# Graph attention layer on one core: the split of an addition, the order of one step, eleven gather places, and new shares of the last chapters

### Which function is being tuned?

```python
hl = x @ Wl.T + bl
hr = x @ Wr.T + br
s = (take(hl, src) + take(hr, dst)) * alpha          # alpha: edge_attr, [E, D]
s = where(s >= 0, s, 0.2 * s)
smax = segment_max(s, dst)
e = exp(s - take(smax, dst))
denom = segment_sum(e, dst)
msg = take(x, src) * (e / take(denom, dst))
x = layernorm(x + segment_sum(msg, dst))
```

### Which lines change?

On even steps from 8 on TensorE still adds the first left row; on odd steps VectorE adds all four (128x512). VectorE's order in a step becomes scan, scan, addition, z, multiply (v), message, from scan, scan, z, addition, message, multiply. TensorE transposes z and makes `ps_q` after the products into `ps_u`, no longer ahead of them. `SLOTS` goes from 10 to 11, which also lets GpSimd run a step further ahead (`lead`). At the end VectorE multiplies chapters 3 and 6 by the reciprocal itself and GpSimd the other five (before: VectorE 6, GpSimd 0 to 5); chapters 1 and 2 get their logarithms earlier, 5 and 6 only after the first normalisation has begun, and the seven chapters are interleaved anew on ScalarE.

```diff
-    SLOTS = 10
+    SLOTS = 11
-    SHARED = 6
+    OWN = (3, 6)
+    NEAR = [c for c in range(CH) if c not in OWN]
+    AFTER = {0: 3, 2: 4, 3: 5, 4: 6}
-    LOG = [STEPS - 10, STEPS - 7, STEPS - 4, STEPS - 1, STEPS - 1, STEPS, STEPS]
-    RECIP = [STEPS - 9, STEPS - 6, STEPS - 3, STEPS - 1, STEPS - 1, STEPS, STEPS]
+    LOG = [STEPS - 10, STEPS - 8, STEPS - 6, STEPS - 1, STEPS - 1]
+    RECIP = [STEPS - 9, STEPS - 7, STEPS - 5, STEPS - 1, STEPS - 1]
+        def added_by_pe(k):
+            return k >= AHEAD and k % 2 == 0
...
-            for c in range(SHARED):
+            for c in NEAR:
                 pool.wait_ge(recip_ok, c + 1)
+                if c > EARLY:
+                    pool.wait_ge(ratio_ok, c)
... TensorE, body(k): this block now stands behind the products into ps_u
-                if has(k):
-                    (four products into ps_q)
-                    pe.wait_ge(z_ok, k + 1)
-                    (four transposes of z into ps_z)
...
-                    if k + 3 >= AHEAD:
+                    if added_by_pe(k + 3):
                         pe.wait_ge(first_in[j], 16 * ((k + 3) // SLOTS + 1))
                         last = nc.tensor.matmul(ps_u[:, 0:D], ident[:, :], xg[:, j, 0, D:ROW],
                                                 start=False, stop=True, skip_group_check=True)
+                if has(k):
+                    (z_ok, msg_ok; four transposes of z into ps_z)
+                    (oh_ok; four products into ps_q)
... VectorE, body(k): the addition and v(k + 2) around z(k), message(k - 1) last
-                    V.tensor_tensor(z[:, k % 2, :], ps_sT[:, :], B[:, k % 3, :], ALU.subtract).then_inc(z_ok, 1)
                 if has(k + 2):
+                    elif not added_by_pe(k + 2):
+                        dve.wait_ge(first_in[j], 16 * ((k + 2) // SLOTS + 1))
+                        V.tensor_tensor(u_of(ps_u), u_of(ps_u), xg[:, j, :, D:ROW], ALU.add).then_inc(h_ok, 1)
+                if has(k):
+                    V.tensor_tensor(z[:, k % 2, :], ps_sT[:, :], B[:, k % 3, :], ALU.subtract).then_inc(z_ok, 1)
+                if has(k + 2):
+                    V.tensor_tensor(v[:, k % 2, :, :], u_of(ps_u), attr[:, j, :, :], ALU.mult).then_inc(v_ok, 1)
                 if has(k - 1):
                     V.tensor_tensor(ex[:, (k - 1) % 2, 1, :, :], u_of(ps_z),
                                     xg[:, (k - 1) % SLOTS, :, 0:D], ALU.mult).then_inc(msg_ok, 1)
-                if has(k + 2):
-                    V.tensor_tensor(v[:, k % 2, :, :], u_of(ps_u), attr[:, j, :, :], ALU.mult).then_inc(v_ok, 1)
... ScalarE, behind the loop
+            deviation(0)
+            act.wait_ge(kept, STEPS)
+            logarithm(5)
+            reciprocal(5)
+            deviation(1)
+            rows(0)
+            deviation(2)
+            rows(1)
+            logarithm(6)
+            reciprocal(6)
+            for c in range(3, CH):
+                deviation(c)
+                rows(c - 1)
+            rows(CH - 1)
...
-                if c + EARLY < CH:
-                    ratio(c + EARLY)
+                if c in AFTER:
+                    ratio(AFTER[c])
```

More of the change, by code:

```diff
@@ L207, in build_gnn_layer @@
         right_ps = sem("right_ps"); r_ok = sem("r_ok"); edge_set = sem("edge_set"); wT_ps = sem("wT_ps"); wT_sb = sem("wT_sb")
-        xT_ps = sem("xT_ps"); xT_sb = sem("xT_sb"); h_ps = sem("h_ps"); left_ok = sem("left_ok"); bias_ok = sem("bias_ok"); edge_ok = sem("edge_ok");
+        xT_ps = sem("xT_ps"); xT_sb = sem("xT_sb"); h_ps = sem("h_ps"); left_ok = sem("left_ok");
         rows_out = [sem(f"rows_out{i}") for i in range(QUADS)]; dv = sem("dv"); const_ok = sem("const_ok")
@@ L635, in body @@
                                                 right[:, bass.ds(ats[k + 3][i], 1), :].rearrange("p a d -> p (a d)"),
-                                                start=(i == 0 and k + 3 >= AHEAD), stop=(i == WIDE - 1 and k + 3 < AHEAD),
+                                                start=(i == 0 and k + 3 >= AHEAD), stop=(i == WIDE - 1 and not added_by_pe(k + 3)),
                                                 skip_group_check=True)
-                    if k + 3 >= AHEAD:
+                    if added_by_pe(k + 3):
                         pe.wait_ge(first_in[j], 16 * ((k + 3) // SLOTS + 1))
@@ L642, in body @@
                     last.then_inc(u_ps, 1)
+                if has(k):
+                    pe.wait_ge(z_ok, k + 1)
+                    if k == 0:
+                        pe.wait_ge(src_sb, 2)
+                    if k >= 1:
+                        pe.wait_ge(msg_ok, k)
+                    for i in range(WIDE):
+                        last = nc.tensor.transpose(ps_z[:, i * D:(i + 1) * D], z[:, k % 2, i * P:(i + 1) * P], ident[:, :])
+                    last.then_inc(z_ps, 1)
+                    j = k % EDGES
+                    if k >= 1:
+                        pe.wait_ge(oh_ok, k)
+                    for i in range(WIDE):
+                        last = nc.tensor.matmul(ps_q[:, i * P:(i + 1) * P], edge[:, j, i * P:(i + 1) * P], node[:, :],
+                                                start=(i == 0), stop=(i == WIDE - 1), skip_group_check=True)
+                    last.then_inc(q_ps, 1)
                 if has(k - 1):
@@ L842, in _ @@
                         ahead(a)
-                for c in range(CH):
+                for c in range(len(LOG)):
                     if LOG[c] == k:
@@ L849, in _, with deviation @@
                         reciprocal(c)
-            for c in range(CH):
+            def deviation(c):
                 act.wait_ge(var_ok, c + 1)
@@ L859, in _, with rows @@
                 nc.scalar.activation(rstd[:, c % 2, :], logs[:, c % 2, :], ACT.Exp, scale=-0.5).then_inc(rstd_ok, 1)
+            def rows(c):
                 act.wait_ge(rstd_ok, c + 1)
@@ L923, in ratio @@
                 cols = slice(c * CH * P, (c + 1) * CH * P)
-                if c < SHARED:
-                    dve.wait_ge(near_ok, 2 * c + 2)
+                if c in NEAR:
+                    dve.wait_ge(near_ok, 2 * NEAR.index(c) + 2)
                 else:
@@ L945, in body @@
                                          ALU.add, ALU.max).then_inc(B_ok, 1)
-                    dve.wait_ge(B_ok, k + 1)
-                    if k >= 2:
-                        dve.wait_ge(z_ps, k - 1)
-                    V.tensor_tensor(z[:, k % 2, :], ps_sT[:, :], B[:, k % 3, :], ALU.subtract).then_inc(z_ok, 1)
                 if has(k + 2):
@@ L958, in body @@
                             .then_inc(h_ok, 1)
+                if has(k):
+                    dve.wait_ge(B_ok, k + 1)
+                    if k >= 2:
+                        dve.wait_ge(z_ps, k - 1)
+                    V.tensor_tensor(z[:, k % 2, :], ps_sT[:, :], B[:, k % 3, :], ALU.subtract).then_inc(z_ok, 1)
+                if has(k + 2):
+                    j = (k + 2) % ATTRS
+                    dve.wait_ge(attr_in[j], 64 * ((k + 2) // ATTRS + 1))
+                    dve.wait_ge(h_ok, k + 3)
+                    if k >= 0:
+                        dve.wait_ge(sT_ps, k + 1)
+                    V.tensor_tensor(v[:, k % 2, :, :], u_of(ps_u), attr[:, j, :, :], ALU.mult).then_inc(v_ok, 1)
                 if k == STEPS:
@@ L984, in left @@
                     dve.wait_ge(b_in_s, 32)
-                    V.tensor_tensor(both[:, 0, :], bias[:, 0, :], bias[:, 1, :], ALU.add).then_inc(bias_ok, 1)
-                    dve.wait_ge(bias_ok, 1)
+                    chained(V.tensor_tensor(both[:, 0, :], bias[:, 0, :], bias[:, 1, :], ALU.add))
                 V.tensor_tensor(left_all[:, q * QUAD:q * QUAD + n, :], ps_left[q % 2][:, 0:n * D].rearrange("p (i d) -> p i d", i=n),
@@ L1095, in _ @@
             V.memset(stats[:, :, :], 0.0).then_inc(lines_ok, 1)
-            V.memset(B[:, 2, GE - 1:GE], -BIG).then_inc(edge_ok, 1)
+            chained(V.memset(B[:, 2, GE - 1:GE], -BIG))
             step = small[:, 14, 0:4]
@@ L1143, in _ @@
             sources(1)
-            dve.wait_ge(edge_ok, 1)
             for q in range(QUADS):
@@ L1163, in some @@
                 dve.wait_ge(shift_ok, c + 1)
+                if c == WHOLE:
+                    dve.wait_ge(yv_ok, WHOLE)
                 if c >= 2:
```

### What does the profiler show before the change?

One profiled execution on the slowest core, in us unless ns is written; L12 is line 12 of the kernel. 1 busy time (PEld: TensorE's weight loads), 2 busy tenths in 40 slices (PEclk: granted clock), 3 DMA queues, 4 the chain that ended last, 5 costly groups with the idle time before them and its releaser, 6 DMA issues. The chain is left out here.

```text
span 1125.1 us, 34930 instructions
## 1 busy us (share of the span) xinstructions
PE 1073.1 (95%) x9319; PEld 1015.8 (90%) x9423; DVE 1072.2 (95%) x1523; ACT 1000.9 (89%) x2609; POOL 826.9 (73%) x860
## 2 busy tenths in 40 slices
PE   6889999999999999999999999999999999999984
PEld 5889999999999999999999999999999999999873
DVE  7899999999999999999999999999999999999977
ACT  4469999999999999999999999999999999898996
POOL 5777777777777777777777777777777777777761
PEclk9899999999999999999999999999999999999998
DMA  9977776766666666666666666767666666666543
GB/s 228 300 202 208 188 189 190 191 190 188 186 190 190 188 190 189 189 189 190 191 186 190 188 188 192 190 184 188 189 186 184 191 185 187 187 186 186 137 115 114
DMA packets 230936, 211.45 MB, mean 188 GB/s; under 512 B 46375, under 2 KB 204286, under 8 KB 230660
## 3 DMA queue, kind: packets, MB, share of 16 engines
q0 software_dynamic: 39744, 107.86, 35.5%
q1 hardware_dynamic: 190442, 100.03, 32.2%
q10 hardware_dynamic: 565, 1.33, 0.4%
HBM read 198.43 MB, written 11.47 MB: 187 GB/s over the span
## 5 line engine op out<-in xcount | busy, mean ns | idle before, releaser
L439 POOL DMA_INDIRECT xg<-gather_rows,srcT x800 | 759.0, 949 | 245.8 <-issue 228.6
L653 PE MATMUL ps_w<-onehot,ex 128*128 128x128 f32 x3328 | 406.1, 275 | 2.6 <-ACT acc L808 2.5
L653 PEld LDWEIGHTS ps_w<-onehot,ex 128*128 128x128 f32 x3328 | 388.3, 192 | 3.9 <-issue 3.8
L939 DVE TENSOR_TENSOR_SCAN ps_F<-line,B,ps_sT 128x512 f32<-128x512 bf16 x208 | 265.5, 1277 | 1.4 <-issue 1.4
L944 DVE TENSOR_TENSOR_SCAN B<-line,ps_F 128x512 f32<-128x512 bf16 x208 | 253.8, 1220 | 7.2
L634 PE MATMUL ps_u<-right,onehotT 128*128 x1664 | 221.4, 276 | 5.2
L634 PEld LDWEIGHTS ps_u<-right,onehotT 128*128 128x128 f32 x1664 | 208.6, 192 | 18.8 <-issue 0.6
L804 ACT ACTIVATE acc<-ps_w 128x768 f32 x208 | 168.8, 811 | 23.6
L949 DVE TENSOR_TENSOR z<-ps_sT,B 128x512 f32<-128x512 f32 x208 | 143.7, 691 | 7.1
L965 DVE TENSOR_TENSOR ex<-ps_z,xg 128x512 f32<-128x512 f32 x208 | 141.3, 679 | 4.6 <-ACT ps_z L775 4.6
L973 DVE TENSOR_TENSOR v<-ps_u,attr 128x512 f32<-128x512 f32 x208 | 141.2, 679 | 0.3
(11 more groups left out here) (264 smaller groups left out, 1141.4 us busy)
## 6 DMA issues: line engine op xcount, KB each, us to landing
attr<-edge_attr_in SPq DMA_DIRECT2D x832, 64.0 KB
line<-step_lines SPq DMA_DIRECT2D x182, 128.0 KB
xg<-gather_rows,srcT POOLq DMA_INDIRECT x800
gather_rows<-acc SPq DMA_DIRECT2D x12, 512.0 KB, 6.5
line<-soon_lines SPq DMA_DIRECT2D x26, 128.0 KB
edge<-step_lines SPq DMA_DIRECT2D x182, 4.0 KB
acc<-x_in SPq DMA_DIRECT2D x6, 448.0 KB, 6.3
xg<-x_in SPq DMA_DIRECT2D x6, 448.0 KB, 6.4
```

What stands on the lines that cost most here:

```text
L439: pool.indirect_dma_start(out=xg[:, k % SLOTS, i, :], out_offset=None, in_=rows_dram, in_offset=bass.IndirectOffsetOnAxis(ap=srcT[:, k * W ...
L653: last = nc.tensor.matmul(columns, ex[:, (k - 1) % 2, c, i, :], onehot[:, (k - 1) % 3, i, :], start=(i == 0), stop=(i == WIDE - 1), skip_g ...
L939: V.tensor_tensor_scan(ps_F[:, :], line[:, k % LINES, 0:GE], ps_sT[:, :], B[:, (k - 1) % 3, GE - 1:GE], ALU.add, ALU.max).then_inc(F_ok, 1)
```

### What were the times without the change?

| what | us |
|---|---|
| median of three runs | 1127.26 (1125.07 to 1127.57) |
| profiled execution's own time; its span | 1126.94; 1125.1 |
| busy: TensorE, VectorE, ScalarE, GpSimd | 1073.1, 1072.2, 1000.9, 826.9 |
| 800 gathers on GpSimd, busy; idle before them for issue | 759.0; 228.6 |
| GpSimd's first and last gather from the table start | 61.34; 1064.93 |
| forward scans that follow one another start at | 702.72, 707.55, 712.38, 717.22 |
| forward scan of step 7; of the last step, 207 | 98.55; 1076.24 |
| addition 128x384; multiplications 128x512, mean of one | 0.557; 0.679 |
| VectorE's waits for gathers, 100 to 850; 850 to 1070 | 2.0; 5.7 |
| last message starts; last output transfer starts | 1083.69; 1121.31 |

### What happened to the run time?

The edit cost 1.6% of the run time.

The changed kernel takes 1144.49 us, median of 8 runs (1141.68 to 1146.30), against 1126.99 for the kernel before: a ratio of 1.0158, 95% interval 1.0145 to 1.0172. It is 17.5 us slower. The profiled execution took 1143.87 us with a span of 1142.0.

What follows compares the result with a forecast made beforehand. The prediction took the circle of z, transposes into ps_sT, scans and addition to bound the loop, no longer the gathers. 1127 + 14 (loop) - 3 (tail) gave about 1138 us; it predicted 1137, 8 in 10 between 1119 and 1144.

Steps and rivals of the forecast that it cites:

- the circle of z, transposes and scans: In the loop: z, transposes into ps_sT, forward scan, backward scan, addition, z; claimed to take 4.90 us, 5.02 on odd steps.
- The steady step: Loop step after the change: 1.31 + 1.14 + 0.48 + 1.97 us, or 4.90; odd steps 5.02, mean 4.96.
- The loop: Steps 7 to 207: 200 steps at a mean of 4.96 us make 992 us, 14 more than before.
- The first steps: Start to the forward scan of step 7: no term in the sum, so kept at the old 98.55 us.
- The tail: After the loop: no 3.09 us wait for GpSimd's chapter 3, two multiplications instead, first deviation earlier; 3 us less.
- The eleventh place: GpSimd's gathers: an eleventh place saves at most 1.4 us of early waits, off the path now.
- The strongest other way: Loop: scan's wait shorter than read, circle under 4.87 us, gathers bind again, about 1121 us; faster was given 0.29.

### Why the kernel got slower, and where the prediction was right or wrong

**The main cause.** The kernel took 1144.5 us in place of 1127.0 because its steady step went from 4.83 to 4.96 us (4.89 on even steps, 5.03 on odd ones), which made the loop 16.8 us longer; 4.2 us lost in the first steps and 4.1 gained in the tail nearly cancel. The step grew by two additive parts.

- The new order on VectorE, 0.06 us. z must end before TensorE may transpose into the only `ps_sT` bank, and the next forward scan needs those transposes: 1.98 us from z's start to the scan. The new order leaves about 1.8 us of VectorE's own work in that distance, z included, where the old one had 2.27. Put alone into the kernel before, it made every steady step 4.89. With half of the transposes left out of the changed kernel, the distance fell to 1.79 us and the mean step to 4.76. With both engines' orders undone in it the mean was 4.90 and the kernel took 1130.3 in place of 1144.5 us, some 4 us of that being the first steps.
- The alternate addition, 0.07 us: 128x512 in place of 128x384 on every second step costs VectorE 0.14 us there. With that undone alone, all steady steps took 4.89 and the kernel 1129.8 us. It isn't bound to the circle of z, transposes and scans: with the old orders the odd steps were longer by the same 0.14.

**Why 0.13 us a step made 17 and not 26 us.** The kernel before had a second limit: gathers at 5.02 us a step. From the forward scan of step 7 to the last it took 977.7 us, where 200 steps of 4.83 would be 966. Some 9.5 of these 12 us lie between steps 145 and 200, in steps of up to 6.06 us, where VectorE waits for gathers (7.7 us in 11 times from 100 to 1060 us); the rest lies in the last few steps. The changed kernel no longer waits for gathers in its loop, so the first 9 to 10 us of slowdown only replaced time already lost. That is also why the new order alone lengthened the loop by just 2.5 us, and the alternate addition with the old orders by 5.7, where both together cost 16.8. Undoing one of the two in the changed kernel gives the loop back 12.5 us (the addition) or 11.1 us (both orders): whichever comes second is paid nearly in full.

**The steady step (predicted 4.90 and 5.02 us, mean 4.96): right.** Measured 4.89, 5.03 and 4.96. The forecast added up the distance between the scans (1.31 us, measured 1.32), from there to the addition (1.14, measured 1.14), the short addition (0.48, measured 0.45) and the way from z's start through the transposes to the scan (1.97, measured 1.98). The wait of 0.09 us from the last transpose to the scan, there in an early step of the kernel before, was the same in the steady ones. The 2.27 and 1.81 us that the forecast gave as work between z and the scan are counted from z's start and so hold z too; the comparison with 1.97 is not touched by that. The direction and the mechanism of the loop followed from it.

**The loop (predicted 14 us more): a little small, 16.8 measured.** The forecast took 200 equal steps. Four of the last take 5.68, 5.53, 5.73 and 5.48 us, since ScalarE makes logarithms and reciprocals between them and the message waits for it up to 0.94 us. That is 2.6 us over 4 times 4.96. The kernel before had such steps too (5.35, 5.58 and 5.49 us), inside its 977.7 us; I carried them in its sum and left them out of the new one.

**The first steps (predicted unchanged): wrong, and the largest miss, 4.2 us.** The forecast put the time up to the forward scan of step 7 at the old 98.55 us, without giving a reason; it came at 102.78. This is the step of the prediction that failed. Both orders share it, and the new tail, the eleventh place and the alternate addition don't. From the loop's first scan to that of step 7 the kernel before took 36.1 us, the new VectorE order alone in it 38.0, the changed kernel with TensorE's order undone 38.3, with VectorE's undone 39.7, the changed kernel 40.1, and with both orders undone 36.1 again. Three things can be read.

- TensorE's order: in the changed kernel the transposes of the first z stand behind eight plus eight products and start at 71.08 in place of 66.98, and ScalarE, in order, holds back its copies for the rows ahead. With this order kept, VectorE's z put right behind its scans and TensorE at the upper level of its clock all through (granted clock 1.00 from 62 to 78 us), the third forward scan came 11.76 us behind the first, where the kernel before took 9.95: 1.8 us.
- VectorE's order: the first z starts 3.04 us behind the first forward scan in place of 2.58, since the addition now stands ahead of it: 0.46 us.
- TensorE's clock: in the changed kernel its mean is 0.72 from 66 to 72 us, between the levels of 0.50 and 1.00. With VectorE's order alone put back as it was, TensorE does the same up to the first z as in the kernel with z right behind the scans, but its clock was 0.58 from 66 to 70 us, four transposes took 1.01 in place of 0.63 us, and the third scan came at 13.13 in place of 11.76 us: about 1.4 us.

Together that is about 3.6 us, and the changed kernel's third scan came 13.56 us behind the first, 3.6 more than before.

The Trainium skill, page "TensorE: Matmul & The Clock Gate", Part 1, tells of two levels, 1.2 and 2.4 GHz, and that activity releases the throttle. The traces agree on the two levels: four transposes take 1.09 us at the lower one and 0.63 at the upper, and the clock is back at 1.00 once TensorE has worked on.

What makes the clock fall just there stays open. TensorE was idle for 2.06 us before the first z in both kernels of the last comparison, and the clock fell in one of them only. The kernel before had its own stretch at the lower level from 62 to 65 us, ahead of the first z, and TensorE then stood idle for only 0.43 us. Each kernel was profiled once, so how much of the 1.4 us another execution would lose isn't known; that part of the miss may be bad luck.

**The tail (predicted 3 us less): right, 4.1 measured.** From the last forward scan to the end it is 48.9 us in the kernel before and with the new VectorE order alone, and 44.4 to 44.8 in six kernels with the new tail (45.3 in the seventh, which leaves out half of the transposes). VectorE's wait of 3.09 us for GpSimd's share of chapter 3 is gone and the two multiplications cost 1.06 and 1.08. How this divides between VectorE's share and ScalarE's new sequence was not tested.

**The eleventh place (predicted at most 1.4 us, off the path): not tested alone, and nothing contradicts it.** GpSimd's last gather starts at 1074.70 in the changed kernel, and VectorE shows no wait for a gather between 100 and 1000 us there, nor in the kernel with both orders undone.

**The total.** 4.2 + 16.8 - 4.1 is 16.9 us between the profiled spans. The forecast of 1137 us (range 1119 to 1144) had the right sign and the right cause for the loop, but 1144.5 lies 0.5 us above the range. The two terms left out, 4.2 for the first steps and 2.6 for the last steps of the loop, are what carried it past; the tail, 1.1 us better than forecast, took back a little.

**The strongest other way** (the scan's wait shorter than read, so that the gathers bind and about 1121 us come out) didn't happen. But it is what the changed kernel does once half of the transposes into `ps_sT` are left out: 1122.0 us in a single run, with the waits for gathers back.

### What carries over to other kernels?

Before reordering an engine that is busy all the time, draw the circles that run through its neighbours and come back: add start-to-start distances around each, not busy times, and compare with the work left beside them. An instruction that frees the only buffer of another engine wants to stand early, but look at which neighbours that makes: with z right behind the scans the wait was gone, and yet the step was the longest of all, 5.10 us, because the multiply then stood right behind the addition that it needs. Orders on two engines are tuned as a pair: with the alternate addition kept, VectorE's old order with TensorE's new one was slower (5.02 us a step) than old with old (4.90) and new with new (4.96). Cost the first and the last few steps of a pipeline apart, since the steady rows say nothing of them.

### What did the runs show of the hardware that was not expected?

A VectorE instruction's price depends on its neighbour. One that doesn't need the one ahead starts 0.08 to 0.10 us before that one's end. One that reads its result starts after it: the multiply 0.09 us after the addition, the backward scan 0.03 us after the forward one. With z right behind the scans and the multiply right behind the addition the same six instructions took 5.10 us a step, against 4.90 with the message between addition and multiply. TensorE's order differs between these two kernels as well, but VectorE waited for no other engine in either from 100 to 1000 us, so the difference is its own. The Trainium skill, page "VectorE: DVE Perf Modes", section "The DRAIN you can't avoid", says that the pipeline empties after each operation and that one which isn't held starts earlier. The second half agrees with these rows. The same page's "Rules for kernel authors" advises to minimise the count of operations and not the semaphores. The count is the same in both kernels here, and what stands behind what was worth 0.19 us a step.
